# Transposed one-hot rows made on ScalarE from the edge destinations, and Wa's node types selected after the product

### What does this kernel compute?

```python
k = typed_linear(x, Wk, ntype, 3).reshape(n, 8, 32)      # q and v likewise
k_e, v_e, q_e = k[src], v[src], q[dst]
# kw, mv: k_e and v_e times a 32x32 matrix for each head, by edge type
a = (kw * q_e).sum(-1) * pri[etype] / sqrt(32)
ex = exp(a - segment_max(a, dst)[dst])
attn = ex / segment_sum(ex, dst)[dst]
h = segment_sum(mv * attn[..., None], dst).reshape(n, 256)
h = typed_linear(h, Wa, ntype, 3)                        # sum over t of (ntype == t) * (h @ Wa[t])
alpha = sigmoid(skip)[ntype][:, None]
x1 = layernorm(x + h * alpha + x * (1 - alpha))
# second layer: messages x1[src] @ weight[rel] * norm * gate, summed at dst, relu, residual, layernorm
```

### Which lines change?

The transposed one-hot matrix is no longer made by TensorE. The destinations of a round's 2048 edges are loaded from HBM into all 121 partitions (`dst_rows`), ScalarE takes the absolute value of destination minus node (`offset_onehotT`) and then Relu of one minus that, in four groups (`make_onehotT`). For Wa, `normalise` no longer makes three rows masked by node type; the plain row is transposed, multiplied by the three matrices into three PSUM regions, and `stats` adds the three products to z, each with its mask as a factor for each row. The query and x buffers become single, and the order of the loads on the DMA queue changes.

```diff
         ident = sb("ident", [P, P])
-        ident_r = sb("ident_r", [P, P], F32R)
...
+        minus_n = sb("minus_n", [P, ROUNDS])
...
-            xb = lsb("xb", [NODES, 2, C])
+            xb = lsb("xb", [NODES, C])
...
-                qb_r = msb("qb_r", [NODES, 2, 2, C], F32R)
+                qb_r = msb("qb_r", [NODES, 2, C], F32R)
+                dst_rows = msb("dst_rows", [NODES, P, U], I32)
...
-                hm = msb("hm", [NODES, NT, C])
-                hmT = msb("hmT", [P, HALVES, NT, NODES])
+                hT = msb("hT", [P, HALVES, NODES])
...
-        b_qe, b_ohT, b_agg, b_tmp, b_out, b_m = bank[0:2], bank[2], bank[3], bank[4], bank[5], bank[6:8]
+        b_qe, b_out01, b_agg, b_tmp, b_out2, b_m = bank[0:2], bank[2], bank[3], bank[4], bank[5], bank[6:8]
...
-            def load(r):
-                wait(sp, qe_used[1], r.nth(QB, -QB))
-                sp.dma_start(qb_r[:, r.par, :, :].rearrange("p k c -> p (k c)").bitcast(F32),
+            def load_queries(r):
+                wait(sp, qe_ready[1], r.nth(QB, 0))
+                sp.dma_start(qb_r[:, :, :].rearrange("p k c -> p (k c)").bitcast(F32),
                              qtab[bass.ds(r.number * NODES, NODES), :]).then_inc(q_loaded[r.par], 16)
-                wait(sp, xs_ready, r.before)
-                sp.dma_start(xb[:NODES, r.par, :], x[bass.ds(r.number * NODES, NODES), :]).then_inc(x_loaded[r.par], 16)
+
+            def load_destinations(r):
+
+                wait(sp, ohT_off, r.number)
+                s = sp.value_load(starts[0:1, bass.ds(r.number, 1)], min_val=0, max_val=E)
+                sp.dma_start(dst_rows[:, :, :].rearrange("n p u -> n (p u)"),
+                             dst_lines[0:1, bass.ds(s, ROUND_EDGES)].to_broadcast([NODES, ROUND_EDGES])
+                             ).then_inc(dst_loaded[r.par], 16)
+
+            def load_rows(r):
+                wait(sp, xs_ready, r.number)
+                sp.dma_start(xb[:NODES, :], x[bass.ds(r.number * NODES, NODES), :]).then_inc(x_loaded[r.par], 16)
...
             def l0(r):
                 if not r.final:
-                    load(r.next())
+                    load_destinations(r.next())
+                    load_queries(r.next())
                 if r.older:
                     store_messages(r.older)
+                load_rows(r)
                 if not r.first:
                     store_x1(r.last())
-            load(Round(sp, 0, 0))
+            load_destinations(Round(sp, 0, 0))
+            load_queries(Round(sp, 0, 0))
...
+            pool.iota(minus_n[:, :], pattern=[[-NODES, ROUNDS]], base=0, channel_multiplier=-1,
+                      allow_small_or_imprecise_dtypes=True)
...
-            def turn_onehot(r, g):
-                if g == 0:
-                    pe.wait_ge(oh_ready, r.done)
-                if g:
-                    pe.wait_ge(ohT_ready[g - 1], r.done)
-                else:
-                    wait(pe, ohT_ready[G - 1], r.number)
-                for q in range(GU):
-                    last = mm(b_ohT[:NODES, q * P:(q + 1) * P], onehot_r[:, r.par, g * GU + q, :], ident_r[:, :],
-                              start=True, stop=True)
-                last.then_inc(ohT_filled[g], 1)
...
-            def turn_h(f, h):
-                if h == 0:
-                    pe.wait_ge(hm_ready, f.done)
-                else:
-                    pe.wait_ge(hT_ready[h - 1], f.done)
-                for t in range(NT):
-                    last = nc.tensor.transpose(b_tmp[:, t * NODES:(t + 1) * NODES],
-                                               hm[:NODES, t, h * P:(h + 1) * P], ident[:NODES, :NODES])
-                last.then_inc(hT_filled[h], 1)
+            def turn_h(f):
+                pe.wait_ge(hN_ready, f.done)
+                for h in range(HALVES):
+                    last = nc.tensor.transpose(b_tmp[:, h * NODES:(h + 1) * NODES],
+                                               hN[:NODES, h * P:(h + 1) * P], ident[:NODES, :NODES])
+                last.then_inc(hT_filled, 1)
 
             def project(f):
-                for h in range(HALVES):
-                    pe.wait_ge(hT_ready[h], f.done)
-                for n, (h, t) in enumerate((h, t) for h in range(HALVES) for t in range(NT)):
-                    last = mm(b_out[:NODES, 0:C], hmT[:, h, t, :], wa[:, t, h, :],
-                              start=(n == 0), stop=(n == 2 * NT - 1))
+                pe.wait_ge(hT_ready, f.done)
+                for to, t in ((b_out01[:NODES, :], slice(0, 2)), (b_out2[:NODES, 0:C], slice(2, 3))):
+                    for h in range(HALVES):
+                        last = mm(to, hT[:, h, :], wa[:, t, h, :], start=(h == 0), stop=(h == HALVES - 1))
                 last.then_inc(wa_done, 1)
...
                 if f:
-                    turn_h(f, 0)
+                    turn_h(f)
                 messages(0)
                 hand_queries(r, 3)
-                if f:
-                    turn_h(f, 1)
                 messages(1)
...
                 turn_back(r)
-                if n:
-                    turn_onehot(n, 0)
                 messages(4)
                 if n:
-                    turn_onehot(n, 1)
                     hand_queries(n, 0)
...
-            def keep_onehotT(r, g):
-                act.wait_ge(ohT_filled[g], r.done)
-                a(onehotT_r[:, g * GU:(g + 1) * GU, :], b_ohT[:NODES, :].rearrange("p (a b) -> p a b", a=GU),
-                  ACT.Copy).then_inc(ohT_ready[g], 1)
-
-            def keep_hT(f, h):
-                act.wait_ge(hT_filled[h], f.done)
-                a(hmT[:, h, :, :], b_tmp[:, 0:NT * NODES].rearrange("p (t n) -> p t n", t=NT),
-                  ACT.Copy).then_inc(hT_ready[h], 1)
+            def offset_onehotT(r):
+
+                act.wait_ge(dst_loaded[r.par], r.loads(1))
+                wait(act, qe_ready[1], r.nth(QB, 0))
+                a(onehotT_r[:, :, :], dst_rows[:, :, :].rearrange("n p u -> n u p"), ACT.Abs,
+                  bias=minus_n[:NODES, bass.ds(r.number, 1)]).then_inc(ohT_off, 1)
+
+            def make_onehotT(r, g):
+
+                act.wait_ge(ohT_off, r.done)
+                o = onehotT_r[:, g * GU:(g + 1) * GU, :]
+                a(o, o.bitcast(F32), ACT.Relu, bias=ones[:NODES, :], scale=-1.0).then_inc(ohT_ready[g], 1)
+
+            def keep_hT(f):
+                act.wait_ge(hT_filled, f.done)
+                a(hT[:, :, :], b_tmp[:, 0:HALVES * NODES].rearrange("p (h n) -> p h n", h=HALVES),
+                  ACT.Copy).then_inc(hT_ready, 1)
...
                 messages(2)
+                if n:
+                    offset_onehotT(n)
                 messages(3)
                 if n:
-                    keep_onehotT(n, 0)
+                    make_onehotT(n, 0)
                 exps(r)
                 if n:
-                    keep_onehotT(n, 1)
+                    make_onehotT(n, 1)
                 messages(4)
                 if f:
                     keep_x1T(f)
                 messages(5)
-                if n:
-                    keep_onehotT(n, 2)
                 if f:
                     gate_exps(f)
                 if n:
-                    keep_onehotT(n, 3)
+                    make_onehotT(n, 2)
+                    make_onehotT(n, 3)
                 messages(6, 7)
...
-                dve.wait_ge(hN_ready, f.done)
-                wait(dve, hT_filled[HALVES - 1], f.number)
-                for t in range(NT):
-                    last = v.tensor_scalar(hm[:NODES, t, :], hN[:NODES, :], calpha[:NODES, bass.ds(f.tile, 1), t],
-                                           None, ALU.mult)
-                last.then_inc(hm_ready, 1)
 
             def stats(f):
                 dve.wait_ge(wa_done, f.done)
                 dve.wait_ge(xs_ready, f.done)
-                v.tensor_tensor(z[:NODES, :], z[:NODES, :], b_out[:NODES, 0:C], ALU.add).then_inc(z_ready, 1)
-                dve.wait_ge(z_ready, f.done)
+                for t, o in enumerate((b_out01[:NODES, 0:C], b_out01[:NODES, C:2 * C], b_out2[:NODES, 0:C])):
+                    v.scalar_tensor_tensor(z[:NODES, :], o, calpha[:NODES, bass.ds(f.tile, 1), t], z[:NODES, :],
+                                           ALU.mult, ALU.add).then_inc(z_ready, 1)
+                    dve.wait_ge(z_ready, f.nth(NT, t + 1))
```

More of the change, by code:

```diff
@@ L263, in build @@
                 hN = z
-                hm = msb("hm", [NODES, NT, C])
-                hmT = msb("hmT", [P, HALVES, NT, NODES])
+                hT = msb("hT", [P, HALVES, NODES])
                 x1T_r = msb("x1T_r", [P, 2, 2, HALVES, NODES], F32R)
             onehot_w = lsb("onehot_w", [P, LB, U, NODES])
+            xr = lsb("xr", [NODES, 2, C])
             mrows = kv[:, :, :, :].rearrange("p b u c -> p (b u c)")[:, 0:LB * U * C].rearrange(
@@ L300, in build @@
             "rel_high", "rel_low", "wr_high", "wr_low", "gw_high", "gw_low"))
-        const_ready, zeroed, rel_ready, ident_high = (sem(n) for n in (
```

(72 more changed lines are left out.)

### Where does the old version spend its time?

How to read it: one execution, slowest core, us unless ns; L and a number is a source line. 1 busy time by engine, 2 the same in 40 slices (tenths; PEclk the granted TensorE clock), 3 DMA queues, 4 the chain that set the end, 5 groups by cost and what they waited for, 6 DMA issues and landing times.

```text
span 2193.0 us, 21317 instructions
## 1 busy us (share of the span) xinstructions
PE 1415.4 (65%) x6758; PEld 1141.1 (52%) x6758; DVE 926.9 (42%) x1927; ACT 496.9 (23%) x1056; POOL 847.4 (39%) x906
## 2 busy tenths in 40 slices
PE   4999995676677766567776677768644434454435
PEld 3878874565566555456555565546422222332224
DVE  7333353754465544454554555446212222232222
ACT  2222222133243332333333333324300000000000
POOL 1130002743332333322235222340275666666662
PEclk9999997788888888788888788888765656676667
DMA  5343365645544455444346443552433333333332
GB/s 117 118 127 108 133 215 171 178 141 161 167 146 134 125 154 164 147 131 131 122 144 203 131 131 122 152 175 77 118 110 90 103 105 103 94 110 104 103 102 61
DMA packets 103747, 286.54 MB, mean 131 GB/s; under 512 B 20689, under 2 KB 40308, under 8 KB 100560
## 3 DMA queue, kind: packets, MB, share of 16 engines
q0 software_dynamic: 56064, 169.35, 25.8%
q1 hardware_dynamic: 47642, 116.69, 17.5%
HBM read 189.33 MB, written 96.65 MB: 130 GB/s over the span
## 4 chain that ended last, share of the span: by engine, by line
PE 48%; issue 19%; another core or an unknown queue 14%; DVE 9%; DMA 5%; POOL 2%; ACT 2%; DVEq 0%; ACTq 0%; SPq 0%; POOLq 0%
PE bank L914 11%; PE bank L825 9%; PE bank L802 8%; PE bank L698 5%; PE bank L760 4%; DMA kv_table<-tstage 4%; PE bank L748 3%; PE bank L704 3%; DVE onehot_r L1310 2%; PE bank L715 2%; POOL kv L623 2%; DVE kv L1318 2%; DVE S L1323 1%; PE bank L722 1%
## 5 line engine op out<-in xcount | busy, mean ns | idle before, releaser
L607 POOL DMA_INDIRECT kv<-kv_table,idx x416 | 416.5, 1001 | 699.6 <-DVE idx L1305 576.4
L623 POOL DMA_INDIRECT kv<-message_table,rows x416 | 394.2, 948 | 287.2 <-issue 123.1
L914 PE MATMUL bank<-kv,onehot_w 128*121 128x256 f32 x832 | 273.9, 462 | 338.8 <-issue 306.5
L914 PEld LDWEIGHTS bank<-kv,onehot_w 128*121 128x121 f32 x832 | 185.7, 225 | 427.1 <-issue 390.8
L802 PE MATMUL bank<-wr_r,x1T_r 128*121 128x512 f32 x1248 | 359.1, 432 | 26.7 <-issue 19.6
L802 PEld LDWEIGHTS bank<-wr_r,x1T_r 128*121 128x121 f32 x1248 | 234.9, 199 | 87.8 <-issue 28.0
L1053 ACT ACTIVATE mstage<-bank,gate 121x256 f32<-121x256 f32 x416 | 171.1, 470 | 235.0 <-PE bank L802 134.1
L825 PE MATMUL bank<-kv,onehot_r 128*121 128x264 f32 x832 | 201.8, 391 | 0.0
L1458 DVE SCALAR_TENSOR_TENSOR z<-bank,xb 121x256 f32<-121x256 f32 x26 | 10.9, 419 | 409.6 <-remote 274.6
L816 PE MATMUL bank<-ident,carry 8*128 8x8 f32 x26 | 6.2, 240 | 273.4 <-DVE carry L1387 264.3
L825 PEld LDWEIGHTS bank<-kv,onehot_r 128*121 128x121 f32 x832 | 149.9, 185 | 28.7
(11 more groups left out here) (137 smaller groups left out, 1690.1 us busy)
## 6 DMA issues: line engine op xcount, KB each, us to landing
message_table<-mstage SPq DMA_DIRECT2D x104, 484.0 KB
kv_table<-tstage SPq DMA_DIRECT2D x26, 1210.0 KB
kv<-kv_table,idx POOLq DMA_INDIRECT x416
kv<-message_table,rows POOLq DMA_INDIRECT x416
query_table<-qstage_r SPq DMA_DIRECT2D x26, 242.0 KB
qb_r<-query_table SPq DMA_DIRECT2D x26, 242.0 KB
kv<-in_Wr POOLq DMA_DIRECT2D x2, 2048.0 KB, 12.7
xb<-in_x SPq DMA_DIRECT2D x26, 121.0 KB
```

Of the source, the lines that this page charges most:

```text
L607: pool.indirect_dma_start(kv[:, par, u, 0:2 * C], None, ktab, bass.IndirectOffsetOnAxis(ap=idx[:, par, u:u + 1], axis=0)).then_inc(kv_land ...
L623: pool.indirect_dma_start(mrows[:, r.q, u, :], None, mtab, bass.IndirectOffsetOnAxis(ap=rows[:, 1, r.number, u:u + 1], axis=0)).then_inc(l ...
L914: last = mm(b_l[r.q][:NODES, 0:C], onehot_w[:, r.q, u, :], mrows[:, r.q, u, :], start=(u == 0), stop=(u == U - 1))
```

### What were the times without the change?

| | before |
|---|---|
| time, median of 3 runs | 2201.22 us |
| profiled execution, its own time | 2194.65 us |
| its span | 2193.0 us |
| mean granted TensorE clock | 0.8 of full speed |
| TensorE matmuls busy | 1415.4 us (65%) |
| VectorE busy | 926.9 us (42%) |
| GpSimd busy | 847.4 us (39%) |
| ScalarE busy | 496.9 us (23%) |

### Faster or slower?

The edit cost 1.1% of the run time.

The kernel after took 2226.4 us (median of 10 runs, 2219.64 to 2236.32) beside 2201.2 us of the kernel before (10 runs): a ratio of 1.0112, 95% interval 1.009 to 1.0134. It is slower by about 25 us, and the forecast was 2162 us. The profiled execution took 2218.02 us, with a span of 2216.3 us.

A forecast was written before the change was run, and what follows sets the result against it. It took TensorE to bound the second half of a first-layer round, over 26 rounds. Its terms: 2201 - 66 - 27 + 22 + 15 + 16 = 2161 us; it predicted 2162 us, range 2105 to 2235.

The forecast's parts named there:

- the price of that pass: ScalarE's pass over 2048 elements ahead of the exponentials, largely covered by TensorE's messages: adds 0.6 us a round, 15 us.
- TensorE's turned matrices: Matmuls of the turned one-hot matrix, in the second half of a round, all go: saves 2.5 us a round, 66 us.
- The three rows masked by node type: VectorE's masked rows between the end of a round's sums and the index copy go: saves about 27 us.
- The three selections that replace one addition to z: Dependent selections on VectorE ahead of the scan across partitions: adds 0.84 us a round, 22 us.
- The load of 968 KB: New load on the DMA engines each round, mostly landing under the gathers: adds 0.6 us a round, 16 us.
- the strongest way to a slower kernel: New load delays the gather's data and the 14.4 us wait by 3.7 us a round, 96 us, to about 2240 us.

The follow-up runs named there:

- the Wa part alone: Kernel before with only Wa's types selected on the product; TensorE still makes the transposed one-hot matrix, loads unchanged: 2192.02 us, ratio 1.0008.

### Why was the prediction wrong?

The forecast was a gain of 39 us, to 2162 us (its terms add up to 2161 us); the kernel lost 25 us. The main cause is ScalarE's pass over the 2048 destinations of a round. It reads with a step of 16 elements (64 bytes), takes 3.85 us, and stands ahead of the first Relu, which TensorE waits for to hand the queries to the edges. With the same pass in the same place reading in order (which permutes the matrix but leaves its size), 2.0 us long, the kernel took 0.9832 of the time before instead of 1.0112.

The stretches of a round that are named here run from the index copy, which starts the next gather, to z, the first addition of Wa's product on VectorE; to turn_back, TensorE's transposes behind the scan across partitions; to the first sum, the first matmul that adds weighted values at the nodes; to den, the maximum that VectorE takes when the sums are done; and to the next index copy. Each length is the mean over 23 rounds of a profile.

Term by term, over 26 rounds:

- The step that failed is the price of that pass: "at most four times 598 ns" by the 512-element copies, "much of it is covered by TensorE's messages", and so 0.6 us a round or 15 us. The copies that served as a yardstick read PSUM in order; the pass does not read in order, and 3.85 us is 1.6 times the upper bound. From turn_back to the first sum a round took 9.44 us; it took 6.99 us with the pass reading in order, and 7.04 us with the strided pass moved out of the way into ScalarE's idle time and its load issued one round earlier: 2.40 us or 62 us in place of 15. So the cover was real, but only as long as a pass of about 2 us, which cost nothing that shows; 3.85 us was too long for it, because TensorE has a single message to do between turn_back and the queries, and the next message needs a copy that stands behind the pass on ScalarE. At the price that was assumed the time would have come out near the forecast: reading in order, the kernel took 0.9832 x 2201.2 = 2164 us. That it would have been so near is in part luck, since the other terms below were off in both directions.
- The Trainium skill, page "ScalarE: Activation LUTs", section "What ACT_TABLE_LOAD costs", gives an activation with a bias for each partition as 280 ns and 0.833 ns per element, 1990 ns at 2048. The run that reads in order agrees (1998 ns); the pass with the step of 64 bytes took 3850 ns, for which that section has no figure. The Trainium skill, page "SBUF — State Buffer", section "Door 1: The DMA port swizzle", says that SBUF has lines of 16 bytes and that each access that crosses to a new one pays a penalty. The two runs agree with that in direction: each element read with the step is in a line of its own, and the pass costs 1.85 us more.
- TensorE's turned matrices were taken as 2.5 us a round, 66 us, by their share of the chain. The place was right and the size too large: with the pass out of the way, turn_back to den took 16.07 us (7.04 + 9.03) instead of 17.76 us (7.96 + 9.80) before, 1.7 us or 44 us.
- The three rows masked by node type, ahead of the index copy, were taken as 27 us: den to the index copy fell from 1.81 to 0.78 us, 27 us. Right.
- The three selections that replace one addition to z were taken as 0.84 us a round, 22 us. They cost 1.15 us from z to turn_back, 30 us: each took 484 ns where the single addition took 421 ns. With the Wa part alone the kernel took 1.0008 of the time before: the two terms cancel, and nothing of the loss is there.
- The load of 968 KB was charged with 16 us, and the strongest way to a slower kernel was that it delays the long wait ahead of z, by 96 us. The kernel did become slower, but not in that way: index copy to z was 21.36 us before and 21.34 us after, and with the load cut to 8 KB the kernel still took 1.0083 of the time before. The two ratios to the time before, 1.0112 and 1.0083, put the load at some 6 us, not told apart from nothing.

The stretches fill the whole round, so what the load costs is inside them and is not added again. With the measured terms the sum is 2201 - 44 - 27 + 30 + 62 = 2222 us, beside 2226.4 us measured. That the terms explain the time is worked out; that the pass is the main cause is shown by the run that changed its access pattern alone. The single buffers for queries and x rows and the new order of the loads were not tried by themselves; the kernel that reads in order has them too and is faster than the kernel before, so the loss does not need them.

How much of the loss between turn_back and the first sum is the waiting and how much the lower clock that follows it was not tried separately. The pass became 1.85 us shorter by reading in order and the stretch 2.45 us. TensorE's granted clock was at 0.50, the lower of its two levels, for 8.56 of the 9.44 us of this stretch in the kernel after, for 6.13 of 7.96 us before, and for 5.28 of 6.99 us with the pass reading in order. That fits a part of the loss being the clock, but no run isolates it.

### What carries over to other kernels?

Work moved from a busy engine to one that is busy 23% of the time is free only as far as others do not wait for it: in the same place a pass of 2.0 us cost nothing that shows and one of 3.85 us cost 62 us. Ask which waits of other engines stand behind it in its program order, and put it where that engine waits anyway (ahead of the carry copy, the same 3.8 us pass, with its load one round earlier, gave 0.9765 instead of 1.0112). Take the yardstick for a new instruction from a row with the same access pattern, not only the same engine and size: reading 2048 elements with a step of 64 bytes took 1.9 times as long as reading them in order.

### What did the runs show of the hardware that was not expected?

- ScalarE reading int32 from SBUF with a step of 16 elements: 3850 ns for 121 x 2048, and 1998 ns in order.
- The stretch from the index copy to z hardly depends on TensorE's work in it. The median was 23.92 us before and 23.86 us after, although six transposes became two and twelve projection records eight; the issue of the last of the 16 gathers ended 20.81 and 20.68 us behind the index copy, so z followed it by 3.1 to 3.2 us. The wait ends with TensorE's own semaphore, which comes late: in the trace the semaphore of the projection rises 0.02 us (before) and 0.13 us (after) ahead of z, as medians, but z comes 12.4 and 14.4 us behind the end of the projection's last record, an end that the profile models (before, in one round: 1011.32 us, and z at 1023.68 us). In the last two rounds, behind the last of these gathers, the semaphore rises 0.01 to 0.02 us behind the record. In 2 of the 23 rounds of either kernel, beside the first two and, before, the last, z came 10.9 to 12.2 us behind the index copy, while the gather was still being issued. What holds the semaphore back was not found; no run isolates it.
